# Spiking MLP: squares of the activations on ScalarE, in place, instead of on GpSimd

### Which function is being tuned?

```python
h = jnp.square(jax.nn.relu(jnp.einsum('bsd,fd->bsf', x, W_fc)))
y = jnp.einsum('bsf,df->bsd', h, W_proj)

def step(mem, _):
    reset = jax.lax.stop_gradient(spike_fn(mem - THRESHOLD))
    mem_new = BETA * mem + y - reset * THRESHOLD
    spk = spike_fn(mem_new - THRESHOLD)
    return (mem_new, spk)
mem0 = jnp.zeros_like(y)
_, spks = jax.lax.scan(step, mem0, None, length=NUM_STEPS)
return jnp.sum(spks, axis=0) / NUM_STEPS
```

### Which lines change?

GpSimd no longer squares. ScalarE squares each unit in the hid tile itself, one unit behind the positive part that it wrote there; the separate tile for the positive parts is gone. The wait for hid to be read by the last batch's projection moves from GpSimd to ScalarE.

```diff
--- before.py
+++ after.py
@@ -1927,7 +1927,7 @@
     U = NCH * NF
     with ExitStack() as ctx:
         open_ffn(nc, ctx, t, 2, NF)
-        open_sb(nc, ctx, t, f2_hT=([P, 2, T], F32), f2_r=([P, NCH, NF, CHUNK], F32), f2_y=([P, 2, NCH, 4, C], F32),
+        open_sb(nc, ctx, t, f2_hT=([P, 2, T], F32), f2_y=([P, 2, NCH, 4, C], F32),
                 f2_n=([P, 2, NCH, 4, C], F32), f2_t=([P, NCH, 4, C], F32), f2_s=([P, NCH, 4, C], F32))
         open_sems(nc, ctx, t, "mlp2_", FFN_SEMS + " sq_done taken drift fires")
         with nc.Block() as block:
@@ -1964,6 +1964,11 @@
 
             @block.scalar
             def _(act):
+                def square(b, i):
+                    act.wait_ge(t.act_done, b * U + i + 1)
+                    r = t.hid[:, i // NF, i % NF, :]
+                    nc.scalar.activation(r, r, ACT.Square).then_inc(t.sq_done, 1)
+
                 for b in range(B):
                     if b >= 2:
                         act.wait_ge(t.h_done, (b - 1) * U)
@@ -1971,8 +1976,11 @@
                     for i in range(U):
                         act.wait_ge(t.h_done, b * U + i + 1)
                         if b:
-                            act.wait_ge(t.sq_done, (b - 1) * U + i + 1)
-                        nc.scalar.activation(t.f2_r[:, i // NF, i % NF, :], t.ps_h[i % 4], ACT.Relu).then_inc(t.act_done, 1)
+                            act.wait_ge(t.y_done, (b - 1) * NCH + i // NF + 1)
+                        nc.scalar.activation(t.hid[:, i // NF, i % NF, :], t.ps_h[i % 4], ACT.Relu).then_inc(t.act_done, 1)
+                        if i:
+                            square(b, i - 1)
+                    square(b, U - 1)
                     for c in range(NCH):
                         act.wait_ge(t.y_done, b * NCH + (c + 1))
                         if b >= 2:
@@ -2042,16 +2050,8 @@
 
             @block.gpsimd
             def _(pool):
-                ln_pool_rstd(nc, pool, t, 0)
                 for b in range(B):
-                    if b + 1 < B:
-                        ln_pool_rstd(nc, pool, t, b + 1)
-                    for i in range(U):
-                        pool.wait_ge(t.act_done, b * U + i + 1)
-                        if b:
-                            pool.wait_ge(t.y_done, (b - 1) * NCH + i // NF + 1)
-                        r = t.f2_r[:, i // NF, i % NF, :]
-                        nc.gpsimd.tensor_tensor(t.hid[:, i // NF, i % NF, :], r, r, ALU.mult).then_inc(t.sq_done, 1)
+                    ln_pool_rstd(nc, pool, t, b)
 
 
 def linear_chain(nc, t, out):
```

### What did one profiled run look like?

One profiled execution on the slowest core, in us unless ns is written; L12 is line 12 of the kernel. 1 busy time (PEld: TensorE's weight loads), 2 busy tenths in 40 slices (PEclk: granted clock), 3 DMA queues, 4 the chain that ended last, 5 costly groups with the idle time before them and its releaser, 6 DMA issues. The chain is left out here.

```text
span 4553.1 us, 84110 instructions
## 1 busy us (share of the span) xinstructions
PE 4068.2 (89%) x30810; PEld 2681.1 (59%) x30810; DVE 2696.5 (59%) x9137; ACT 2634.8 (58%) x5867; POOL 284.7 (6%) x328
## 2 busy tenths in 40 slices
PE   6989999987965599997999999999849999999997
PEld 4565655655743467665666665666535565655655
DVE  5656666654444311113776767767677767677676
ACT  1868777782342133333776767767417767677674
POOL 0111111110031000000000000000120000000000
PEclk7999999998987699998999999999969999999998
DMA  2000000001000000000000000000000000000000
GB/s 72 2 2 2 2 2 2 2 2 48 1 1 0 1 1 0 0 0 20 8 6 7 8 6 6 6 6 8 1 2 8 8 6 6 6 8 6 6 8 19
DMA packets 22108, 34.92 MB, mean 8 GB/s; under 512 B 4313, under 2 KB 18530, under 8 KB 21218
## 3 DMA queue, kind: packets, MB, share of 16 engines
q1 hardware_dynamic: 21730, 29.94, 2.1%
HBM read 27.84 MB, written 2.10 MB: 7 GB/s over the span
## 5 line engine op out<-in xcount | busy, mean ns | idle before, releaser
L574 ACT COPY pT_L<-ps_t 128x512 f32<-128x512 f32 (+1 forms) x1280 | 644.2, 547 | 634.8 <-PE ps_t L375 630.1
L566 ACT ACTIVATE sc_L<-sc_L,low_L 128x128 f32<-128x128 f32 (+7 forms) x1024 | 797.2, 780 | 22.9 <-DVE low_L L473 19.4
L375 PE MATMUL ps_t<-ident,sc_L 128*128 128x128 f32 x4608 | 661.7, 280 | 36.7 <-DVE sc_L L483 18.4
L375 PEld LDWEIGHTS ps_t<-ident,sc_L 128*128 128x128 f32 x4608 | 504.1, 141 | 292.5 <-issue 185.3
L364 PE MATMUL ps_s<-kT_L,qT_L 64*128 64x512 f32 (+3 forms) x3072 | 645.1, 522 | 4.2 <-DVE sc_L L467 1.7
L388 PE MATMUL ps_o<-pT_L,vv_L 128*64 128x256 f32 (+1 forms) x5120 | 554.5, 363 | 5.0 <-DVE oT_L L487 5.0
L483 DVE TENSOR_SCALAR sc_L<-sc_L,rinv_L 128x128 f32<-128x128 f32 (+7 forms) x1024 | 486.0, 517 | 18.3
L388 PEld LDWEIGHTS ps_o<-pT_L,vv_L 128*64 128x64 f32 x5120 | 347.8, 137 | 235.4 <-issue 41.8
L1158 PEld LDWEIGHTS ps_o<-f_w,hid_F 128*128 128x128 f32 x3328 | 393.2, 192 | 65.2 <-issue 59.3
L364 PEld LDWEIGHTS ps_s<-kT_L,qT_L 64*128 64x128 f32 x3072 | 249.3, 185 | 290.3 <-issue 171.3
L467 DVE TENSOR_SCALAR_CACHE_REDUCE sc_L<-ps_s 128x512 f32<-128x512 f32 x512 | 332.2, 686 | 129.2 <-PE ps_s L364 129.2
(11 more groups left out here) (330 smaller groups left out, 5164.2 us busy)
## 6 DMA issues: line engine op xcount, KB each, us to landing
wbuf_L<-in_wqkv SPq DMA_DIRECT2D x64, 192.0 KB, 2.3
f_w<-in_f_w SPq DMA_DIRECT2D x2, 2304.0 KB, 11.0
f_w<-in_f_w SPq DMA_DIRECT2D x2, 1024.0 KB, 7.1
out_x<-x SPq DMA_DIRECT2D x4, 512.0 KB, 3.2
wmod<-in_wmod SPq DMA_DIRECT2D x1, 1536.0 KB, 6.6
w_out<-in_w_out SPq DMA_DIRECT2D x2, 512.0 KB, 4.3
cos<-in_cos SPq DMA_DIRECT2D x1, 512.0 KB, 5.3
sin<-in_sin SPq DMA_DIRECT2D x1, 512.0 KB, 6.3
```

What stands on the lines that cost most here:

```text
L375: mm = nc.tensor.transpose(TURNED[c % 2][:, (q * H + h) * P:(q * H + h + 1) * P], t.sc[:, i % SLOTS, h, (k + q) * P:(k + q + 1) * P], t.id ...
L566: nc.scalar.activation(t.sc[:, i % SLOTS, h, 0:w], t.sc[:, i % SLOTS, h, 0:w], ACT.Exp, bias=t.low[:, r:r + 1], scale=-1.0, accum_out=t.rs ...
L574: nc.scalar.copy(t.pT[:, i // 2 % 2, k * H:(k + m) * H, (i % 2) * P:(i % 2 + 1) * P], TURNED[c % 2][:, 0:m * H * P].rearrange("p (j c) -> ...
```

### How long did it take before?

| | |
|---|---|
| time, median of 3 runs | 4553.99 us (4552.72 to 4554.21) |
| the profiled execution's own time | 4555.21 us |
| its span | 4553.1 us |
| mean granted TensorE clock | 0.952 |
| busy over the whole span | PE 89%, VectorE 59%, ScalarE 58%, GpSimd 6% |
| this stage in the trace | about 3260.5 to 3401.2 us |
| from 3300 to 3330 us, busy | PE 17.5, VectorE 21.1, ScalarE 7.7, GpSimd 9.9 us |

### What did the forecast say?

The prediction took VectorE and GpSimd taking turns to bound the stage, then VectorE's own 24.5 us period; 12.3 + 12.5 + 6.7 - 1, about 31 us less, gave 4523 us, range 4516 to 4531.

### Did it help?

Change in run time: -0.67%.

The changed kernel took 4525.75 us (median of 6 runs, 4521.51 to 4527.51), the kernel before 4553.81 us (median of 6, 4552.42 to 4558.69). The ratio is 0.9933, 95% interval 0.9923 to 0.9943: faster by 28 us, or 0.7%.

What follows compares the result with a forecast made beforehand.

Steps and rivals of the forecast that it cites:

- The period: Between first decays of successive batches: VectorE's own work sets 24.5 us, 12.3 us less, in two of the three periods.
- The third period: Last period between first decays: four pairs of neuron steps shrink from 2.97 to about 1.3 us, returning some 6.7 us.
- Batch 0: First batch of the stage: no gain, as its ScalarE chain ends when GpSimd's does now.
- The last batch: Scaling to copied projection takes about 20 us, as long as VectorE needs, so perhaps 1 us is lost.
- The whole kernel: Total kernel time: 4523 us predicted, about 31 us less; faster given 0.96.
- The rival: ScalarE loads tables twice per unit, 1.28 us each; about 30 us per batch, kernel near 4587 us; slower given 0.02.
- Sharing with GpSimd: VectorE's scale step takes 7.96 us beside GpSimd's squares, 2.14 us alone.

### Why was the prediction right?

**Main cause.** The kernel got 28 us faster because the squares left GpSimd, where they did two kinds of harm. They stood in its queue behind the inverse roots of the batch after, which wait for VectorE's steps, so they came late; and when they ran, VectorE's steps beside them took longer (the scale step 7.96 us in place of 2.14 us, a pair of neuron steps 2.97 us in place of 1.28 us). In the profiled pair the stage fell from 141.56 to 109.69 us, by 31.87 us, more than the median of the whole kernel moved. Removing one harm alone gives only a part. With the squares on ScalarE but held back to the old moment the stage is still 133.26 us long (4547.4 us in all); with ScalarE's early squares and products that nobody reads on GpSimd it is 127.51 us (4545.7 us in all); with the squares early but still on GpSimd, 130.24 us (4544.2 us in all).

**How the two harms share the gain.** Given back alone, sharing costs 17.8 us of the stage and lateness 23.6 us, of which 2.5 us are the experiment's own; together they cost 31.9 us. They don't add up, because in the kernel before, the slowed scale step lay in the shadow of the late projection. VectorE had to wait again when it was done with it:

```profile
3318.74 0.43 DVE L1992 TENSOR_SCALAR f_s<-f_y 128x512 f32<-128x512 f32 x1 [3.31 <-ACT f_n L1982]
```

So in the two periods from batch 0 to batch 2 the lateness set the pace. Given back alone, it made up 9.8 of the 12.5 us and 11.3 of the 12.7 us by which they had shrunk. The rest, 2.6 and 1.4 us, comes out of the rows too. Four squares and the start of the projection took 4.1 us from the roots on with GpSimd, 2.4 us with ScalarE; and the projection took 9.65 and 9.86 us against 8.80 and 10.26 us. In the third period the squares were not late, and the 6.8 us gained there are the sharing: with the squares early but still on GpSimd it stayed at 24.29 us. And had only the lateness been taken away, the slowed scale step would have come out of the shadow, as the products that nobody reads show: 5.8 us in each of the two periods.

**The period.** The prediction said that VectorE's own work would set the period, the time from the first decay step of one batch to that of the next, at 24.5 us in place of 36.8 us. It measured 24.29 and 24.66 us: 12.5 and 12.7 us less. (The prediction's sum writes 12.3 us for one and 12.5 us for the other, without saying why they differ.) The sum by VectorE's rows was enough because the projection was always there first.

**The third period.** The prediction said that it would lose the slow stretch beside GpSimd's squares, four pairs of neuron steps at 2.97 us in place of 1.3 us, 6.7 us in all. It fell from 24.28 to 17.51 us, by 6.8 us.

**Batch 0.** The prediction gave it no gain. From the start of the stage to the first decay step it took 25.37 us before and 25.36 us after. (In three of the experiments, with the squares on GpSimd, on ScalarE or left out, it was 24.8 us; TensorE's hidden layer took 8.3 us there and 8.85 us in these two.)

**The last batch.** The prediction took off perhaps 1 us, as VectorE would wait for the last projection. That step was missed, though it is a small one. The chain from scaling to the copied projection took 19.3 us (3329.01 to 3348.33), not the 20 us said, and its result lay there 0.24 us before VectorE asked. With the squares left out altogether VectorE did wait there, for 0.78 us, so the two are close to a tie. Without that term the prediction's sum is 31.5 us; the stage shows 31.87 us.

**The whole kernel.** The prediction was 4523 us and the median 4525.75 us. In the profiled pair the stage itself gave slightly more than was forecast, so the microseconds that the medians lack are not seen in it. The changed kernel's own runs lie between 4521.51 and 4527.51 us, and in six traces the stage begins anywhere from 3257.4 to 3263.8 us, though nothing ahead of it was changed. The profiled pair differs by 33.7 us (4555.21 and 4521.51), the medians by 28.1 us. Ahead of the stage TensorE's busy time runs from 2908.7 to 2917.2 us over the six traces, for the same 22964 matmuls, and is least where the stage begins first and greatest where it begins last; that of VectorE and that of ScalarE each stay within 1.2 us. So the difference goes with TensorE's work; why that differs stays open.

**The rival.** The prediction's way to a slower kernel was a table load at every turn between positive part and square. There is none in the stage: one positive part and one square follow each other every 1.0 us, and none of ScalarE's 89 instructions is a load. The prediction's reason against it was thin: it named squares of another stage that ran without loads, but those have no positive part between them, so they could not show what an alternation costs. The Trainium skill, in "ScalarE: Activation LUTs", section "Table sets: the hidden batching unit", says that cheap functions such as the positive part are in every set. The trace agrees in that 32 squares alternate with 32 positive parts without a load. And with the squares left out altogether the stage took 110.00 us, so ScalarE's added 14 us cost nothing that can be seen.

**Sharing with GpSimd.** That the two engines slow each other was read by the prediction from one pair of rows, a scale step of 7.96 us beside products and of 2.14 us without them. It was shown by products on GpSimd that no one waits for, beside ScalarE's early squares: they alone bring back 7.96 us. The Trainium skill, "SBUF — State Buffer", section "Who interferes with whom", explains it by a pair of ports that the two engines share as an exclusive lock, for GpSimd against VectorE's two-input operations and its fast one-input copies and scalings. The runs agree on which operations slow down: with products of the same shape on GpSimd, two-input neuron steps went from 1.28 to 2.97 us a pair, while the LN aggregation, which has one input, took 0.64 us for its eight instructions both beside GpSimd's squares (with the squares moved ahead of the roots) and without them.

### What carries over to other kernels?

Ask of an engine that is 6% busy what its queue makes wait: in-order work that needs nothing from a slow chain should not stand behind work that does. Moving a step costs nothing where the engine that takes it has slack in that very stretch, and it pays twice if the old engine's work slows the one that sets the pace, as GpSimd's squares slowed VectorE's steps. Sum the pace-setting engine's own rows for the new period, then check that each of its inputs arrives within it, the last batch's too.

### What was not expected of the hardware?

Which of the two engines loses is not fixed. In the kernel before, no square took longer than 1.48 us, and VectorE gave way. With the squares moved ahead of the roots on GpSimd, one of them took 14.67 us (the view of one line: count, then min/median/max in ns, first and last start):

```profile
L2052 POOL TENSOR_TENSOR hid_F<-f_r x32: 1035/1204/14666, 3272.3 to 3361.8; 128x512 f32<-128x512 f32 x32
```

With products that nobody reads on GpSimd, beside ScalarE's squares, one took 15.18 us:

```profile
L2063 POOL TENSOR_TENSOR f_r<-f_w x32: 1037/1039/15176, 3274.4 to 3374.8; 128x512 f32<-128x512 f32 x32
```

The next product started only when the long one was over (3366.39 us in the second case). In both, VectorE's steps ran on at 1.28 us a pair meanwhile, and GpSimd got its turn only about when VectorE came to something other than two-input steps, the LN statistics in the one, the first comparison of batch 3 in the other. The Trainium skill, in "SBUF — State Buffer", section "Who interferes with whom", says "Issue order, not op shape, decides who blocks", and the runs agree in that the same pair of operations came out both ways: as strict turns (2.97 us a pair, GpSimd 1.4 us each) and as one engine shut out across some twenty instructions of the other. By the same section of the Trainium skill the one that issues first holds the shared pair for the whole instruction; the wait measured here is longer, as VectorE's instructions are about 0.6 us each and GpSimd waited through some twenty of them. What decides between the two was not isolated. For a reader of profiles it means that a GpSimd instruction of 15 us among ones of 1 us is a waiting one, and that its busy time counts that wait: 60.31 us of GpSimd in the stage with the reordered squares, against 43.22 us for the same work before.
